# Parts written in three transfers, constants behind the first norms, a second buffer for the first pair's maxima, and new places in the order of work

**Trace summary.** The page is one execution under the profiler, slowest core; times in us unless marked ns, Lnnn a source line. Parts: engine busy times, 40 slices in busy tenths (PEclk is TensorE's granted clock), DMA queues, the critical chain, the costliest instruction groups (busy, mean ns, idle before and its releaser), DMA issues.

```text
span 1586.3 us, 25556 instructions
## 1 busy us (share of the span) xinstructions
PE 1279.6 (81%) x7825; PEld 596.9 (38%) x7825; DVE 923.4 (58%) x3169; ACT 1011.0 (64%) x2117; POOL 553.5 (35%) x683
## 2 busy tenths in 40 slices
PE   3168878889988979978898979988999999567980
PEld 2011212123444434423344434433444445356760
DVE  7345655458765554589765554589545453863544
ACT  0168776886676858856676758866888887213440
POOL 5100103013523252345423252345422223664446
PEclk9569887888999989978999989988999999758995
DMA  1410022100223333110323233110322322034521
GB/s 40 120 53 26 8 65 73 33 14 18 90 67 96 94 109 95 55 47 20 100 67 97 85 112 95 55 47 22 105 80 80 83 66 72 24 98 126 153 63 37
DMA packets 139388, 110.70 MB, mean 70 GB/s; under 512 B 13891, under 2 KB 119284, under 8 KB 139252
## 3 DMA queue, kind: packets, MB, share of 16 engines
q1 hardware_dynamic: 135156, 100.67, 22.4%
q0 software_dynamic: 4096, 8.40, 1.7%
HBM read 79.00 MB, written 29.62 MB: 68 GB/s over the span
## 4 chain that ended last, share of the span: by engine, by line
PE 48%; DVE 18%; ACT 14%; issue 8%; POOL 6%; SPq 4%; DMA 3%; POOLq 0%; DVEq 0%; ACTq 0%
PE psum L1365 44%; ACT ebuf L876 6%; DVE diff L1183 6%; ACT diff L891 5%; SPq L590 2%; ACT hid L908 2%; POOL parts L784 1%; POOL z_rows L758 1%; POOL y_rows L769 1%; PE psum L1443 1%; DVE acc L1351 1%; POOL qk_r L798 1%; POOL parts L802 1%; DMA w_buf<-in_L_ffn_W_dram 1%; DMA qs<-mrows 1%
## 5 line engine op out<-in xcount | busy, mean ns | idle before, releaser
L876 ACT ACTIVATE ebuf<-psum 128x512 f32<-128x512 f32 x1024 | 553.5, 613 | 110.3 <-PE psum L1365 107.1
L1183 DVE CUSTOM_DVE_ANT_0 diff<-psum,diff 128x512 f32<-128x512 f32 x512 | 332.9, 688 | 337.0 <-PE psum L1365 196.0
L891 ACT ACTIVATE diff<-psum 128x1024 f32<-128x1024 f32 x256 | 265.3, 1036 | 117.7 <-PE psum L1365 99.0
L1365 PE MATMUL psum<-ks,qs 48*128 48x512 bf16 x1024 | 230.8, 422 | 84.1 <-DMA ks<-kd_parts 28.9
L1365 PE MATMUL psum<-ebuf,vbuf 128*32 128x512 f32 x2048 | 297.1, 661 | 0.6 <-ACT ebuf L876 0.6
L1365 PE MATMUL psum<-qs,ks 51*128 51x512 bf16 x1024 | 257.7, 406 | 42.3 <-ACT ebuf L876 36.1
L778 POOL COPY vbuf<-v_all 128x64 f32<-128x64 f32 x64 | 13.0, 235 | 408.2 <-ACT ot L887 408.2
L822 POOL TENSOR_TENSOR prod<-prod 128x512 f32<-128x512 f32 x32 | 40.7, 1273 | 320.7 <-DVE prod L1050 320.5
L1365 PEld LDWEIGHTS psum<-ks,qs 48*128 48x128 bf16 x1024 | 52.4, 95 | 260.2 <-issue 96.0
L1365 PEld LDWEIGHTS psum<-qs,ks 51*128 51x128 bf16 x1024 | 65.4, 95 | 217.3 <-ACT ebuf L876 148.4
L908 ACT ACTIVATE hid<-psum,b_tile 128x128 f32<-128x128 f32 x368 | 105.1, 379 | 49.8 <-PE psum L1365 49.6
(11 more groups left out here) (250 smaller groups left out, 1844.6 us busy)
## 6 DMA issues: line engine op xcount, KB each, us to landing
w_buf<-in_L_ffn_W_dram SPq DMA_DIRECT2D x160, 256.0 KB
qk_parts<-parts SPq DMA_DIRECT2D x96, 128.0 KB, 2.4
qs<-qk_parts SPq DMA_DIRECT2D x64, 96.0 KB, 2.3
ks<-qk_parts SPq DMA_DIRECT2D x64, 96.0 KB, 2.2
ebuf<-in_L_ffn_W_dram SPq DMA_DIRECT2D x24, 256.0 KB, 3.6
rows_in<-z_rows SPq DMA_DIRECT2D x44, 128.0 KB, 2.2
y_rows_dram<-rows_out SPq DMA_DIRECT2D x44, 128.0 KB, 1.8
kd_parts<-parts SPq DMA_DIRECT2D x24, 128.0 KB, 2.4
```

The lines of the kernel that those rows point to most:

```text
L876: act.activation(ebuf[:, g % 2, 2 * half + hd, :], score[n % SCORE_BANKS][:, :], ACT.Exp, scale=ATT_SCALE).then_inc(exp_done, 1)
L891: act.activation(diff[:, :, :], bank[:, 0:2 * HALF].rearrange("p (a n) -> p a n", a=2), ACT.Relu)\
L1183: ins = nc.vector.tensor_tensor_reduce(diff[:, hd, :], bank[:, hd * HALF:(hd + 1) * HALF], diff[:, hd, :], 1.0, LOWEST, ALU.add, ALU.max, ...
L1365: return pe.matmul(dst, lhsT, rhs, start=first, stop=last, **kw)
```

**Timings so far.**

| | before |
|---|---|
| median of 3 | 1593.87 us (1587.13 to 1594.99) |
| profiled execution | 1588.01 us |
| its span | 1586.3 us |
| mean granted clock of TensorE | 0.891 |
| TensorE busy | 1279.6 us (81%) |
| ScalarE busy | 1011.0 us (64%) |
| VectorE busy | 923.4 us (58%) |
| GpSimd busy | 553.5 us (35%) |
| DMA | 110.70 MB, mean 70 GB/s |

**Reference program.**

```python
xn = layernorm(x)
# branch 1, segments of 32 tokens, 16 heads of 8
q, k, v = heads(rms(xn) @ Wq.T), heads(rms(xn) @ Wk.T), heads(rms(xn) @ Wv.T)
pq, pk = elu(q) + 1, elu(k) + 1
S = cumsum over segments of (pk^T v);  inter = pq @ S_excl;  intra = tril(pq pk^T) @ v
x_out = xn + ((inter + intra) / (pq . z)) @ Wo.T
gates = softmax(causal scores of xn @ Wu.T against segment means, and against the running mean)
s = gate_current * x_out + sum_n gates[n] * (pq @ S_cum[n])
# branch 2
h = layernorm(xn) * g1 + c1;  q, k, v = split(h @ w_qkv + b_qkv)
x2 = xn + softmax(q k^T / sqrt(8)) v @ w_o + b_o
h2 = layernorm(x2) * g2 + c2;  top-2 of h2 @ gate_w + gate_b, ew = softmax of the two
f = x2 + sum_e ew[e] * (relu(h2 @ W1[e] + b1[e]) @ W2[e] + b2[e])
out = x + s * silu(f)
```

**Modification.**

- The six slots of a half's parts are written in three transfers (of three, two and one slots) rather than six; a query part is repeated by a broadcast of the source. The scratch tensors in DRAM have the slot as an outer dimension, and pairs are read from them by strided rows.
- For the first batch, the query parts are written from ScalarE's queue and the key parts from SyncE's. The second half's key parts have a buffer of their own, so that their cut does not wait for the first half's writes; WRITE_PARTS of the first queries comes before the second queries.
- GpSimd waits for the first norms ahead of the memsets of `ks`, which are also shorter; the other constants are made after its first and second cut.
- In the first pair DIFFER and MAXIMUM alternate between `diff` and a second buffer in `fin`.
- All places in the order have new values. The last batch has tables of its own (LAST_LINEAR_AT, LAST_ROUTE_AT, LAST_EXPERTS_AT, LAST_FINAL_AT), and the gathers and the final part of the batch before it too (LATE_GATHER_AT, LATE_FINAL_AT).

```diff
+RUNS = ((0, 3), (3, 5), (5, 6))
...
-SUMMED_AT = 7.485
-SUMS_AT = 8.249
+SUMMED_AT = 7.66602
+SUMS_AT = 8.12089
...
     for v in range(UNITS):
-        for stage, step in LINEAR_AT:
-            yield 8 * (v + PAIRS) + step, (stage, v, 0)
+        t = v - (UNITS - TILES)
+        for stage, step in LINEAR_AT if t < 0 else LAST_LINEAR_AT[t]:
+            yield 8 * (v + PAIRS if t < 0 else UNITS) + step, (stage, v, 0)
...
-        for stage, j, step in FINAL_AT:
-            yield over + step, (stage, b, j)
+        for stage, j, step in FINAL_AT if b < B - 2 else LATE_FINAL_AT if b < B - 1 else LAST_FINAL_AT:
+            yield (over if b < B - 1 else after) + step, (stage, b, j)
...
+        diff_b = fin[:, :, :].rearrange("p t d -> p (t d)").rearrange("p (a n) -> p a n", a=2)
+
+        def diff_of(i, j):
+
+            return diff_b if i == 0 and j % 2 else diff[:, :, :]
...
-        scratch_d = nc.dram_tensor("kd_parts", (B * H, QK_ROWS, HALF), BF16, kind="Internal").ap()
-        scratch = nc.dram_tensor("qk_parts", (2, B * H, QK_ROWS, T), BF16, kind="Internal").ap()
+        scratch_d = nc.dram_tensor("kd_parts", (B, len(K_PARTS), P, HALF), BF16, kind="Internal").ap()
+        scratch = nc.dram_tensor("qk_parts", (2, B, len(K_PARTS), P, T), BF16, kind="Internal").ap()
...
+        def parts_of(w, hp):
+
+            return parts[:, (w if hp > 1 or w == 0 else 1 + hp) if w < 2 else (1 if hp < 2 else 2), :, :]
+
+        def write_parts(engine, w, hp):
+            b, half = hp // 2, hp % 2
+            engine.wait_ge(parts_ready[w], hp + 1 if w < 2 else b + 1)
+            to = scratch[w, b][:, :, half * HALF:(half + 1) * HALF] if w < 2 else scratch_d[b]
+            for n, (first, last) in enumerate(RUNS):
+                size = last - first
+                if w:
+                    part = parts_of(w, hp)[:, 0:size, :]
+                else:
+                    part = parts_of(w, hp)[:, n:n + 1, :].broadcast_to([P, size, HALF])
+                engine.dma_start(to[first:last].rearrange("s p t -> p s t"), part)\
+                    .then_inc(first_keys_out if w == 1 and hp == 0 else parts_out[w], 16)
...
-            def write_parts(w, hp):
-                b, half = hp // 2, hp % 2
-                sp.wait_ge(parts_ready[w], hp + 1 if w < 2 else b + 1)
-                for slot, part in enumerate(PARTS[w]):
-                    rows = slice(slot * DK, (slot + 1) * DK)
-                    to = (scratch[w, b * H:(b + 1) * H, rows, half * HALF:(half + 1) * HALF] if w < 2 else
-                          scratch_d[b * H:(b + 1) * H, rows, :])
-                    sp.dma_start(to, parts[:, w, part, :]).then_inc(parts_out[w], 16)
...
+            pool.wait_ge(xh_ready, 1)
             for i in range(BUFS):
-                link(pool.memset(ks[i][32:64, :], -1.0))
-                link(pool.memset(ks[i][96:128, :], -1.0))
...
+                link(pool.memset(ks[i][32:64, 0:T], -1.0))
+                link(pool.memset(ks[i][96:128, 0:T], -1.0))
...
                 elif stage == CUT and (j >= 2 or i == 0):
                     cut(i, j)
+                    if j == 0:
+                        constants()
+                    elif j == 1:
+                        last_constants()
...
-                if stage == SCORES:
+                if stage == WRITE_PARTS and j < 2 and i == 0:
+                    write_parts(act, i, j)
+                elif stage == SCORES:
...
                     bank = job.take(act)
-                    need(act, freed["max_read"], MAXIMA * i + j)
-                    act.activation(diff[:, :, :], bank[:, 0:2 * HALF].rearrange("p (a n) -> p a n", a=2), ACT.Relu)\
+                    need(act, freed["max_read"], MAXIMA * i + j if i else j - 1)
+                    act.activation(diff_of(i, j), bank[:, 0:2 * HALF].rearrange("p (a n) -> p a n", a=2), ACT.Relu)\
                         .then_inc(freed["diff_read"], 1)
```

More of the change, by code:

```diff
@@ new lines @@
+PAIR_AT = ((LOAD_PAIR, 2.28510), (VALUES, -1.15504), (SPLIT, 5.30732), (TURN, 6.25218), (LOAD_ROWS, 6.56724))
+SUMMED_AT = 7.66602
+SUMS_AT = 8.12089
+LINEAR_AT = ((SCALED, -4.79111), (NORMED, -1.55912), (PROJECTED, -0.01203), (PRODUCTS, 0.73907), (MEANS, 1.23501),
+    (SEGMENTS, 3.93231), (WEIGHTS, 4.88474), (PREFIX0, 4.86212), (GATES, 6.19467), (PREFIX1, 5.08075), (NUMERATOR,
+    6.18530), (STATES, 6.04609), (RETRIEVE0, 7.45078), (RETRIEVE1, 7.81075), (RETRIEVED, 9.21691), (AVERAGED,
+    7.21928), (DIVIDED, 9.27439), (OUTPUT, 10.58354))
@@ new lines @@
+ROUTE_AT = ((SHIFT, 0, -0.68371), (TURN_ON, 0, 0.36031), (MIX, 0, 1.14809), (NORM2, 0, 1.61229), (NORM2, 1,
+    2.12713), (NORM2, 2, 2.55501), (NORM2, 3, 3.78112), (NORM2, 4, 4.50911), (NORM2, 5, 4.87673), (NORM2, 6,
+    4.90454), (NORM2, 7, 4.96687), (TURN_Z, 0, 5.13084), (LOGITS, 0, 6.97519), (TOP, 0, 7.32920), (TOP, 1, 8.95406),
+    (RANKS, 0, 10.60811), (OWNERS, 0, 12.47682), (SCATTER, 0, 13.19498), (SCATTER, 1, 13.45841), (SCATTER, 2,
+    13.57664), (SCATTER, 3, 14.61093), (PICK, 0, 14.72463), (TURN_EW, 0, 15.58034), (BIAS2, 0, 17.91375))
@@ new lines @@
+EXPERTS_AT = (15.99591, 16.37112, 17.17676, 18.58062, 20.00538, 20.26649, 22.00098, 22.11600, 22.27964, 22.98826,
[5 rows of a table added]
+LAST_LINEAR_AT = (((SCALED, -3.64228), (NORMED, -1.04368), (PROJECTED, 0.16409), (PRODUCTS, 0.68634), (MEANS,
+    0.55510), (SEGMENTS, 2.44518), (WEIGHTS, 3.29210), (PREFIX0, 3.31673), (GATES, 5.12348), (PREFIX1, 3.87258),
+    (NUMERATOR, 7.21869), (STATES, 4.38717), (RETRIEVE0, 6.21080), (RETRIEVE1, 6.94718), (RETRIEVED, 7.92948),
+    (AVERAGED, 10.00897), (DIVIDED, 10.78314), (OUTPUT, 12.42689)), ((SCALED, 2.62318), (NORMED, 6.71946),
+    (PROJECTED, 7.70451), (PRODUCTS, 8.26043), (MEANS, 8.48651), (SEGMENTS, 10.11937), (WEIGHTS, 12.49965),
+    (PREFIX0, 12.48507), (GATES, 13.29215), (PREFIX1, 12.86911), (NUMERATOR, 14.12091), (STATES, 13.31007),
+    (RETRIEVE0, 13.54403), (RETRIEVE1, 13.57434), (RETRIEVED, 16.07936), (AVERAGED, 14.16835), (DIVIDED, 15.66366),
+    (OUTPUT, 18.28420)), ((SCALED, 8.98057), (NORMED, 14.35148), (PROJECTED, 14.68608), (PRODUCTS, 15.51371),
+    (MEANS, 14.71501), (SEGMENTS, 15.51825), (WEIGHTS, 20.25145), (PREFIX0, 18.84641), (GATES, 20.92840), (PREFIX1,
+    19.69555), (NUMERATOR, 21.42937), (STATES, 20.84835), (RETRIEVE0, 22.53738), (RETRIEVE1, 22.87011), (RETRIEVED,
+    24.02464), (AVERAGED, 24.41750), (DIVIDED, 24.45309), (OUTPUT, 25.53217)), ((SCALED, 17.98445), (NORMED,
+    20.34768), (PROJECTED, 23.12252), (PRODUCTS, 24.17726), (MEANS, 25.09314), (SEGMENTS, 27.34132), (WEIGHTS,
+    27.48037), (PREFIX0, 26.73783), (GATES, 29.11818), (PREFIX1, 28.50361), (NUMERATOR, 28.76365), (STATES,
+    29.12087), (RETRIEVE0, 29.70532), (RETRIEVE1, 30.19883), (RETRIEVED, 32.67115), (AVERAGED, 30.47606), (DIVIDED,
+    32.61870), (OUTPUT, 35.18880)), ((SCALED, 26.41302), (NORMED, 30.04572), (PROJECTED, 31.11564), (PRODUCTS,
+    31.58401), (MEANS, 32.23662), (SEGMENTS, 34.22842), (WEIGHTS, 35.39155), (PREFIX0, 33.90649), (GATES, 37.12835),
+    (PREFIX1, 37.01398), (NUMERATOR, 38.37508), (STATES, 37.16641), (RETRIEVE0, 38.03424), (RETRIEVE1, 38.05072),
+    (RETRIEVED, 38.85873), (AVERAGED, 39.67643), (DIVIDED, 39.77788), (OUTPUT, 40.90724)), ((SCALED, 35.63284),
+    (NORMED, 37.59639), (PROJECTED, 38.11086), (PRODUCTS, 40.10387), (MEANS, 40.93295), (SEGMENTS, 41.13007),
+    (WEIGHTS, 41.27044), (PREFIX0, 41.85895), (GATES, 42.31205), (PREFIX1, 42.45775), (NUMERATOR, 45.72434),
+    (STATES, 43.30488), (RETRIEVE0, 45.23613), (RETRIEVE1, 45.80593), (RETRIEVED, 50.00756), (AVERAGED, 47.00599),
+    (DIVIDED, 48.09434), (OUTPUT, 51.06534)), ((SCALED, 42.72666), (NORMED, 43.39143), (PROJECTED, 46.18948),
+    (PRODUCTS, 47.56642), (MEANS, 47.12322), (SEGMENTS, 48.92629), (WEIGHTS, 52.62340), (PREFIX0, 49.54192), (GATES,
+    52.93407), (PREFIX1, 51.83546), (NUMERATOR, 53.94712), (STATES, 52.10398), (RETRIEVE0, 53.49236), (RETRIEVE1,
+    54.61769), (RETRIEVED, 55.77669), (AVERAGED, 55.38778), (DIVIDED, 56.94159), (OUTPUT, 59.99646)), ((SCALED,
+    46.83025), (NORMED, 53.54432), (PROJECTED, 54.82900), (PRODUCTS, 55.78876), (MEANS, 59.69944), (SEGMENTS,
+    60.64169), (WEIGHTS, 62.38746), (PREFIX0, 60.34600), (GATES, 62.55284), (PREFIX1, 60.46672), (NUMERATOR,
+    61.77395), (STATES, 61.26211), (RETRIEVE0, 63.67750), (RETRIEVE1, 65.90716), (RETRIEVED, 66.43315), (AVERAGED,
+    62.89051), (DIVIDED, 64.17161), (OUTPUT, 72.37832)))
@@ new lines @@
+LAST_ROUTE_AT = ((SHIFT, 0, -4.06640), (TURN_ON, 0, 0.49137), (MIX, 0, 1.84939), (NORM2, 0, 1.96368), (NORM2, 1,
+    2.01700), (NORM2, 2, 2.08712), (NORM2, 3, 2.91961), (NORM2, 4, 3.03111), (NORM2, 5, 3.27324), (NORM2, 6,
+    3.64046), (NORM2, 7, 3.67359), (TURN_Z, 0, 4.30835), (LOGITS, 0, 5.86536), (TOP, 0, 6.50333), (TOP, 1, 7.08003),
+    (RANKS, 0, 8.36126), (OWNERS, 0, 8.42942), (SCATTER, 0, 9.41973), (SCATTER, 1, 9.89346), (SCATTER, 2, 10.59129),
```

(116 more changed lines are left out.)

47 lines of the change are left out of this document (21 added, 26 removed), and 14 rows, old and new, of tables (EXPERTS_AT, LAST_EXPERTS_AT).

**Effect.** Change in run time: -2.5%.

| | before | changed |
|---|---|---|
| median | 1594.14 us (1587.13 to 1594.99) | 1553.60 us (1549.54 to 1554.24) |
| ratio to before | | 0.975, 95% interval 0.9717 to 0.9782 |
| profiled span | 1586.3 us | 1552.5 us |
| mean granted clock | 0.891 | 0.894 |

The changed kernel is 2.5% faster, about 40 us (35 to 45 by the interval), more than twice the 18 us that were forecast. The two profiled spans differ by 33.8 us; the profiled execution of the kernel before took 1588.01 us, 6 us less than its median, which is most of the gap to 40 us. Busy times hardly moved (TensorE 1279.6 to 1279.4 us, ScalarE 1011.0 to 1018.5 us), so the time was taken out of waits.

A forecast was written before the change was run, and what follows sets the result against it. The change was taken to act at the two ends: a start chain of about 91 us, on which all hangs, and TensorE's idle time at the end. 4 + 5 + 3 + 6 = 18 us, from 1593.9 to about 1576 us, range 1553 to 1597.

The forecast's parts named there:

- 12 us at the start: Chain up to the first score, about 91 us: norms 4 us, writes 5 us and first pair's maxima 3 us.
- 6 us in the last batch: At the end, TensorE busy 28.64 and 34.95 of 50 us; places made for it fill some: 6 us, most uncertain.
- nothing in between: Between the two ends, the new order of places was counted as no gain.
- a starved TensorE: In the 1250 us between the ends, 1.5% more waits give back all gain: about 1602 us; slower 0.11.
- The norms: At the start, eight VectorE operations stretched by GpSimd memsets give back about 6 us; 2 us charged for memsets, net 4.
- The writes: At the start, own buffer, half the issues and second queue land the last part 4 to 7 us earlier; counted 5.
- The first pair's maxima: In the first pair, two buffers cut the period from 2.57 to about 2.1 us, 0.4 x 7: 3 us.

**Why the prediction was wrong.**

The prediction said faster, 1576 us from 1593.9, as a sum of 12 us at the start, 6 us in the last batch and nothing in between. The direction was right, the start nearly right, and the sum less than half of what came: 1553.6 us, ratio 0.975, about 40 us. **The cause of the gain is two things of about the same size: the earlier start, and the last batch's own places in the order.** With all code changed but every place as before the kernel took 1575.67 us (18 us, 15 to 21, below before, of which its trace shows 12.9 at the start); with the last batch's own tables added, 1558.95 us (17 us more by the medians, 20 us by the ratios 0.9886 and 0.9761). The new places of the overlapped batches add nothing that can be told from zero (0.975 against 0.9761).

- **The last batch, the step that failed.** It was priced at 6 us, from TensorE being busy only 28.6 and 35.0 of 50 us in two stretches, with the words that places made for it "may fill some of it". It was a guess at a share and not a length, taken from 100 us of a stretch of 230 us: nothing was read of how long TensorE waited there, for whom. The trace before has 86 us without a matmul in it, among them one wait of 10.0 us for GpSimd's products of a linear tile, 3.7 us for the first scattered rows, and nine waits for ScalarE among the experts, 6.0 us. In the kernel with the old steady places (those of the overlapped batches) the own tables cut the stretch from the last pair's output to the end from 232.2 to 212.9 us: 10.2 us ahead of the experts, 7.0 among them, 2.2 behind. Of these 19 us some 13 are waits of TensorE, and 6 the same matmuls at a higher granted clock (0.68 for 0.66, and 0.98 for 0.95 among the experts), which no term of the sum had. Four traces with own tables have 212.9 to 216.2 us for that stretch, three with the old places there (in one of them the routing's were new) 230.2 to 232.2 us: 14 to 19 us in place of 6.
- **Where those 14 to 19 us sit.** Not in the routing alone. With only the routing's places new the kernel took 1576.79 us, ratio 0.9911, no better than with none. The slots were known 7 us earlier, but GpSimd, which takes its work in order, had a linear tile and a final product ahead of the scatter and began it at 52.0 instead of 52.8 us after the last pair's output (44.9 us with all of the own tables). The gain needs the linear, the expert or the final places moved too; which of them carries it was not tried.
- **The last batch in the others' new places.** With the last batch in the new places of the others the kernel took 1585.54 us, 32 us more than the changed kernel, and the last stretch 250.7 us. The new steady order by itself is a loss there (230.2 us before), and the own tables hide that. The prediction named a starved TensorE as the way to the slower side, but looked for it between the ends; it lies in the last batch. Its price for that way does not add up either: 1.5% of 1250 us is 19 us, which gives back the 18 us and leads to about 1594 us, not 1602.
- **The norms, 4 us forecast.** In the traces the first keys' writes begin 6.0 us earlier (37.47 to 31.45 us). The norms themselves end 6.4 us earlier, and of this 0.4 us are lost up to the writes, where 2 us had been charged for the memsets behind the norms. VectorE's small operation took 1.39 us beside a GpSimd memset and 0.17 us without. Not every operation is held: beside these memsets the ones with one input tensor (TENSOR_SCALAR) took 0.8 to 1.4 us, those with two (TENSOR_TENSOR) 0.17 us.
- **The writes, 5 us forecast.** The loads of the first pair begin 12.3 us earlier (59.57 to 47.32 us), 6.3 us beyond the norms' share, but it now takes 9.0 us from the first load to the first maxima and not 6.1, so 3.4 us are left. The slower loads were no term of the sum. The mechanism was partly wrong: with the own buffer and the second queue in place, the number of issues is worth nothing that shows. With six transfers again the first maxima came 1.0 us later (57.36 us), as late as in a kernel with three (57.35 us). That leaves the rest with the keys' own buffer, behind which the wait of 4.44 us is gone, and the second queue, which were not tried apart. The Trainium skill (Trainium Kernel Development and Optimization, "Key Constraints") says that issuing from several queues saves issue time only; no run here separates that.
- **The first pair's maxima, 3 us forecast.** 4.0 us in the traces, and 3.85 us when the second buffer alone was taken away. The period went from 2.57 to 2.02 us, with VectorE and the product for its next bank as the bound, as forecast (2.1 us; seven times the difference of 0.47 us is 3.3 us).
- **The start as a whole.** 12 us forecast, 13.3 us at the first exponentials (11.5 to 13.4 us over the six traces with the new start), 15 to 21 us in the total with the order unchanged. The few us beyond are not explained. The middle of the program, from the first exponentials to the last pair's output, took 1256.0 us in one and 1266.8 us in another of the kernels that share their steady places, 9 of these us by 630 us, where nothing in the two differs yet, so one profiled execution of each can't assign them. Transfers and loads have changed in the overlapped batches too; what that is worth was not tried apart, and the middles (1264.2 us before; 1256.0, 1266.8 and 1263.0 us with the new code and the old steady places) show no effect.

The range, 1553 to 1597 us, held the time by 0.6 us. That was luck: it was drawn around a sum that had the last batch at a third of its worth.

**What to carry to other kernels.**

The last batch of a pipelined kernel has nothing to overlap with, so it can pay to give it an order of its own: read for that stretch whom the bounding engine waits for, and how long, and not a busy share. These waits are candidates and no price: here TensorE was without a matmul for 86 us, and the new places took away some 12 to 14 of them. A stage made ready earlier gains little while an in-order engine has other work ahead of it (slots 7 us earlier, scatter 0.8 us earlier). A new order for the steady part must be judged with the drain, the last batch that runs beside nothing, apart: the same places gained nothing measurable in the steady part and cost 20 us at the end.

**What was not expected of the hardware.**

- Fewer, larger DMA issues are not proportionally cheaper: three issues took 2.65 us (0.88 each; 2.34 to 2.64 us in five other traces), six of the same bytes in total 3.41 us (0.57 each).
- Loads of a pair from the scratch with the slot outside took about twice the issue time: 0.79 to 0.89 us for two before, 1.42 to 1.67 us after. From the first load to the first maxima it took 2.9 us longer, 1.9 us of them in the issues up to the last load that the first product waits for.
- Runs of one kernel spread more than a start-up gain of 4 us: with the last batch in the others' places they went from 1574.78 to 1593.73 us. Granted clocks of the profiled executions lay between 0.886 and 0.904, and the one with the highest, 0.904, was the fastest of all, 1546.19 us, although its start was 3.9 us worse in the maxima. The granted clock is at the lower level, 1.2 GHz (0.50), from 40 to 60 us, where TensorE was busy for 0.00 of 20 us before and 2.68 us after. The Trainium skill (TensorE: Matmul & The Clock Gate, "What's actually happening") has the throttled state as the default, released by activity. The trace agrees only in part: in the changed kernel the clock is at 2.4 GHz (1.00) again from 86 us on, after TensorE had been busy throughout from 82 us, but the first matmuls of both kernels, at 10.5 us and with none before them, were granted 1.00 too.
